# Second attention's scores from the 32 rows of a head, and a router with fewer small VectorE operations

### What is the reference?

```python
# second attention: heads H = 8, DH = 16
qkv = x @ w_qkv + b_qkv
q, k, v = ...                      # (b, H, n, DH)
attn = softmax(einsum('bhqd,bhkd->bhqk', q, k) * C ** -0.5)
out = einsum('bhqk,bhkd->bhqd', attn, v)
t = t + out @ w_out + b_out
# router
logits = einsum('btd,ed->bte', layernorm(t), router_w) + router_b
topk_val, topk_idx = top_k(logits, 2)
weights = softmax(topk_val)
# each token's two experts; y_e is the gated MLP of expert e
out = sum over the two chosen e of weights[e] * y_e(layernorm(t))
```

### What does the change do?

The second attention's projection columns are laid out on chip so that a head owns 32 adjacent rows: 16 for the high part of the queries and 16 for the low part. The keys' high and low parts are written into `k1` directly in that layout, and the scores multiply the 32 rows of one head. The block-diagonal tiles, their clearing on POOL and the eight DMAs per image go. ScalarE writes the rounded queries times a 0/1 column `is_low`, and VectorE then takes `q - that` on all 128 rows. The biases come by 16 DMAs in place of 2, and ScalarE permutes the weights with five copies at the start. In the router the comparison reads the integer indices directly, in one instruction in place of a cast and two; the two products `mine` become one on POOL, and the sum `both` moves to POOL.

```diff
-C0_DMAS, C1_DMAS, F_DMAS = (2 + NCH) * 16, 8 * 16, 16
+C0_DMAS, C1_DMAS, F_DMAS = (2 + NCH) * 16, 22 * 16, 16
-        kst1 = sa_("kst1", [128, 2, 2, TOK], f32r)
-        kbd1 = [sa_(f"kbd1_{p}", [128, 2, 2, 4, TOK], f32r) for p in range(2)]
+        k1 = sa_("k1", [128, 2, 2, 2, TOK], f32r)
# SyncE
-            sp.dma_start(bq1s[:, :], bq1).then_inc(d_c1, 16)
-            sp.dma_start(bk1s[:, :], bk1).then_inc(d_c1, 16)
+            for r in range(4):
+                for t in range(2):
+                    rows, of_head = slice(PAD1 * r + D1 * t, PAD1 * r + D1 * t + D1), slice(64 * t + D1 * r, 64 * t + D1 * r + D1)
+                    sp.dma_start(bq1s[rows, :], bq1[of_head, :]).then_inc(d_c1, 16)
+                    sp.dma_start(bk1s[rows, :], bk1[of_head, :]).then_inc(d_c1, 16)
-                    wait(sp, m_klo, M.j + 1)
-                    for h in range(8):
-                        rows = slice(D1 * h, D1 * h + D1)
-                        sp.dma_start(kbd1[M.par][rows, :, :, h % 4, :].bitcast(f32), kst1[rows, :, :, :].bitcast(f32))\
-                          .then_inc(k1_dma[M.par], 16)
# POOL
-                if X is not None and X.j in (2, 3):
-                    pool.memset(kbd1[X.par][:, :, :, :, :].bitcast(f32), 0.0).then_inc(z_k1, 1)
+                    if n == 3 and K is not None:
+                        pool.wait_ge(q_place, K.j + 1)
+                        wait(pool, q_fin, K.j * 3)
+                        pool.tensor_tensor(mine[:, :, :, :], chose[:, :, :, :],
+                                           place[:, :, :].unsqueeze(1).to_broadcast([128, 2, 2, E]), ALU.mult).then_inc(q_mine, 1)
+                    if n == 6 and L is not None:
+                        pool.wait_ge(q_top, L.j * 3 + 3)
+                        wait(pool, q_a1, L.j)
+                        wait(pool, q_pos, L.j - 1)
+                        pool.tensor_tensor(both[:, L.par, :, :], chose[:, 0, :, :], chose[:, 1, :, :], ALU.add).then_inc(q_both, 1)
# ScalarE, after iteration -1
-                    a.activation(w1s[:, 0:QK1], w1s[:, 0:QK1], ACT.Copy, scale=SCALE1).then_inc(c_w1s, 1)
+                    for k in range(2):
+                        for t in range(2):
+                            a.activation(w1p[:, k * QK1:(k + 1) * QK1].rearrange("p (g r t d) -> p g r t d", g=2, t=2, d=D1)
+                                         [:, :, :, t, :],
+                                         w1s[:, k * QK1:(k + 1) * QK1].rearrange("p (g t r d) -> p g t r d", g=2, t=2, d=D1)
+                                         [:, :, t, :, :], ACT.Copy, scale=(SCALE1, 1.0)[k])
+                    a.activation(w1p[:, 2 * QK1:], w1s[:, 2 * QK1:], ACT.Copy).then_inc(c_w1s, 1)
# VectorE, router
-                        v.tensor_copy(ixf[:, :, :], ix8[:, :, 0:2]).then_inc(q_top, 1)
-                        for k in range(2):
-                            last = v.tensor_tensor(chose[:, k, :, :], iota[:, :].unsqueeze(1).to_broadcast([128, 2, E]),
-                                                   ixf[:, :, k:k + 1].to_broadcast([128, 2, E]), ALU.is_equal)
+                        if K is not None:
+                            v.wait_ge(q_mine, K.j + 1)
+                        v.tensor_tensor(chose[:, :, :, :], iota[:, :].unsqueeze(1).unsqueeze(1).to_broadcast([128, 2, 2, E]),
+                                        ix8[:, :, 0:2].rearrange("p s k -> p k s").unsqueeze(3).to_broadcast([128, 2, 2, E]),
+                                        ALU.is_equal).then_inc(q_top, 1)
-                        v.tensor_tensor(both[:, L.par, :, :], chose[:, 0, :, :], chose[:, 1, :, :], ALU.add).then_inc(q_both, 1)
-                        for k in range(2):
-                            last = v.tensor_tensor(mine[:, k, :, :], chose[:, k, :, :], place[:, :, :], ALU.mult)
# TensorE
-                            pe.wait_ge(k1_dma[Bm.par], Bm.half * 128 + 128)
-                                               q1[:, Bm.par, n // 4, qc * 128:(qc + 1) * 128],
-                                               kbd1[Bm.par][:, part, n // 4, n % 4, :],
+                                               q1[r:r + PAD1, Bm.par, g, qc * 128:(qc + 1) * 128],
+                                               k1[r:r + PAD1, Bm.par, part, g, :],
```

More of the change, by code:

```diff
@@ L144, in hybrid_kernel @@
         bk1s = sb("bk1s", [C, 2])
+        is_low = sb("is_low", [128, 1])
+        bq1l = sb("bq1l", [C, 2])
         bv1s = sb("bv1s", [128, 2])
@@ L167, in hybrid_kernel @@
         ix8 = sb("ix8", [128, 2, 8], u32)
-        ixf = sb("ixf", [128, 2, 2])
         rdel = sb("rdel", [128, 2, 1])
@@ L205, in hybrid_kernel @@
         wvl = sa_("wvl", [C, H0 * D0], f32r)
+        w1p = sa_("w1p", [C, W1COLS])
         w1h = sa_("w1h", [C, W1COLS], f32r)
@@ L293, in hybrid_kernel @@
         d_fw, d_f = sem("d_fw"), sem("d_f")
-        z_half, z_kv, z_k1 = sem("z_half"), sem2("z_kv"), sem("z_k1")
+        z_half, z_kv, z_low = sem("z_half"), sem2("z_kv"), sem("z_low")
         c_w0h, c_w0l, c_wvh, c_wvl, c_w1s, c_w1h, c_w1l, c_bq, c_bias = (
@@ L306, in hybrid_kernel @@
         xt_dma = [sem("xt_dma0"), sem("xt_dma1")]
-        k1_dma = [sem("k1_dma0"), sem("k1_dma1")]
         m_xb, m_o, m_t, m_st, m_ag, m_eps, m_pow, m_tn, m_T, m_hi, m_lo, m_k, m_khi, m_klo, m_q, m_qhi, m_qlo = (
@@ L315, in hybrid_kernel @@
         res_dma = sem("res_dma")
-        q_top, q_d, q_exp, q_both, q_den, q_fin, q_w2, q_a1, q_pos, q_place, q_slot = (
+        q_top, q_d, q_exp, q_both, q_den, q_fin, q_w2, q_a1, q_pos, q_place, q_slot, q_mine = (
             sem(n) for n in ("q_top", "q_d", "q_exp", "q_both", "q_den", "q_fin", "q_w2", "q_a1", "q_pos", "q_place",
-                             "q_slot"))
+                             "q_slot", "q_mine"))
         slot_dma = sem2("slot_dma")
@@ L425, in iteration @@
                     sp.dma_start(res2[:, R.cols(TOK)], t2[:, :, :].rearrange("p s c -> p (s c)")).then_inc(res_dma, 16)
-                if M is not None:
-                    wait(sp, m_klo, M.j + 1)
-                    if M.j < 2:
-                        sp.wait_ge(z_k1, M.j + 1)
-                    for h in range(8):
-                        rows = slice(D1 * h, D1 * h + D1)
-                        sp.dma_start(kbd1[M.par][rows, :, :, h % 4, :].bitcast(f32), kst1[rows, :, :, :].bitcast(f32))\
-                          .then_inc(k1_dma[M.par], 16)
             def after(i):
@@ L632, in iteration @@
                         a.wait_ge(m_k, M.j + 1)
-                        wait(a, k1_dma[(M.par + 1) % 2],
-                             (M.half + M.par) * 128 if M.j > 0 else 0)
+                        wait(a, sb_mm, (M.j - 1) * BU)
                         for g in range(2):
-                            last = a.activation(kst1[:, 0, g, :], pM[:, g * TOK:(g + 1) * TOK], ACT.Identity,
+                            last = a.activation(k1[:, M.par, 0, g, :], pM[:, g * TOK:(g + 1) * TOK], ACT.Identity,
                                                 bias=bk1s[:, g:g + 1])
@@ L662, in iteration @@
                         if M.j == 0:
-                            a.wait_ge(c_bq, 1)
+                            a.wait_ge(z_low, 2)
                         wait(a, sb_mm, (M.j - 1) * BU)
@@ L666, in iteration @@
                             last = a.activation(q1[:, M.par, g, :], pM[:, g * TOK:(g + 1) * TOK], ACT.Identity,
-                                                bias=bq1x[:, g:g + 1])
+                                                scale=is_low[:, 0:1], bias=bq1l[:, g:g + 1])
                         last.then_inc(m_qhi, 1)
@@ L719, in after @@
                     a.wait_ge(d_c1, C1_DMAS)
-                    a.activation(w1s[:, 0:QK1], w1s[:, 0:QK1], ACT.Copy, scale=SCALE1).then_inc(c_w1s, 1)
+                    for k in range(2):
[5 more added lines that the diff above has]
+                    a.activation(w1p[:, 2 * QK1:], w1s[:, 2 * QK1:], ACT.Copy).then_inc(c_w1s, 1)
                     a.wait_ge(c_w1s, 1)
-                    a.activation(w1h[:, :], w1s, ACT.Copy).then_inc(c_w1h, 1)
+                    a.activation(w1h[:, :], w1p[:, :], ACT.Copy).then_inc(c_w1h, 1)
                     a.activation(bq1x[:, :], bq1s[:, :], ACT.Copy, scale=SCALE1).then_inc(c_bq, 1)
@@ L841, in iteration @@
                     if L is not None and n == 4:
-                        v.wait_ge(q_top, L.j * 4 + 1)
+                        v.wait_ge(q_top, L.j * 3 + 1)
                         wait(v, q_exp, L.j)
@@ L848, in iteration @@
                     if L is not None and n == 5:
-                        v.wait_ge(q_top, L.j * 4 + 2)
-                        v.tensor_copy(ixf[:, :, :], ix8[:, :, 0:2]).then_inc(q_top, 1)
-                    if L is not None and n == 6:
-                        v.wait_ge(q_top, L.j * 4 + 3)
-                        for k in range(2):
-                            last = v.tensor_tensor(chose[:, k, :, :], iota[:, :].unsqueeze(1).to_broadcast([128, 2, E]),
```

(38 more changed lines are left out.)

### Where does the old version spend its time?

How to read it: one execution, slowest core, us unless ns; L and a number is a source line. 1 busy time by engine, 2 the same in 40 slices (tenths; PEclk the granted TensorE clock), 3 DMA queues, 4 the chain that set the end, 5 groups by cost and what they waited for, 6 DMA issues and landing times. The chain is left out here.

```text
span 835.2 us, 19818 instructions
## 1 busy us (share of the span) xinstructions
PE 652.2 (78%) x6838; PEld 550.4 (66%) x6838; DVE 537.6 (64%) x1593; ACT 510.3 (61%) x1427; POOL 473.3 (57%) x524
## 2 busy tenths in 40 slices
PE   3787988988988879798888989886753398979820
PEld 2576877776777768677776877665542287868710
DVE  5655767878869777786977868684333355545522
ACT  3545888787867777776776766565540265655510
POOL 6354556557575675756567564655553245555545
PEclk9668999999989998998999989799685599999975
DMA  7002103124031330403224030321722222222248
GB/s 203 12 1 33 22 14 91 20 73 100 12 97 20 86 74 31 102 9 97 35 70 99 11 99 12 93 35 68 204 109 80 61 64 78 77 78 67 67 116 218
DMA packets 54218, 59.26 MB, mean 71 GB/s; under 512 B 10370, under 2 KB 49410, under 8 KB 53602
## 3 DMA queue, kind: packets, MB, share of 16 engines
q1 hardware_dynamic: 44918, 45.65, 21.9%
q0 software_dynamic: 4544, 9.38, 3.3%
q10 hardware_dynamic: 4656, 2.95, 1.3%
HBM read 36.00 MB, written 28.64 MB: 77 GB/s over the span
## 5 line engine op out<-in xcount | busy, mean ns | idle before, releaser
L539 POOL TENSOR_TENSOR pb<-pb,rcb 128x512 f32<-128x512 f32 x128 | 155.5, 1214 | 194.0 <-DVE rcb L829 193.6
L584 POOL DMA_INDIRECT ysl<-yo,dst x78 | 74.6, 957 | 76.5 <-DVE yo L1111 46.0
L1210 PE MATMUL pTB<-ident,pb 128*128 128x128 f32 x512 | 89.5, 303 | 11.7 <-ACT ptb L709 8.2
L695 ACT ACTIVATE pb<-pSB,mxb 128x256 f32<-128x256 f32 x128 | 59.5, 469 | 61.2 <-DVE mxb L937 60.5
L547 POOL TENSOR_TENSOR pa<-pa,rca 128x512 f32<-128x512 f32 x64 | 66.7, 1043 | 31.9 <-DVE rca L1002 31.9
L709 ACT ACTIVATE ptb<-pTB 128x512 f32<-128x512 f32 x128 | 77.0, 601 | 4.8 <-PE pTB L1210 4.0
L695 ACT ACTIVATE pb<-pSA,mxb 128x256 f32<-128x256 f32 x128 | 59.7, 475 | 30.0 <-DVE mxb L937 22.9
L1210 PEld LDWEIGHTS pTB<-ident,pb 128*128 128x128 f32 x512 | 65.1, 155 | 16.1 <-issue 10.2
L937 DVE TENSOR_REDUCE mxb<-pSB 128x2 f32<-128x512 f32 x64 | 43.8, 684 | 47.1 <-PE pSB L1179 24.4
L573 POOL DMA_INDIRECT slots<-rec,slot x64 | 63.1, 986 | 17.6 <-issue 17.1
L1179 PE MATMUL pSB<-kbd,q 128*128 128x256 f32 x256 | 47.5, 310 | 19.7 <-issue 17.8
(11 more groups left out here) (214 smaller groups left out, 1998.0 us busy)
## 6 DMA issues: line engine op xcount, KB each, us to landing
slots<-sel_dram SPq DMA_DIRECT2D x16, 1040.0 KB
kbd<-kst SPq DMA_DIRECT2D x128, 64.0 KB
xt<-slots SPq DMA_DIRECT2D x39, 130.0 KB
xch<-x_ch_dram SPq DMA_DIRECT2D x4, 512.0 KB, 6.9
xt<-x_tok_dram SPq DMA_DIRECT2D x16, 128.0 KB
xch<-t SPq DMA_DIRECT2D x16, 128.0 KB, 2.0
fw<-f_dram SPq DMA_DIRECT2D x1, 2048.0 KB, 9.1
yc<-ysl SPq DMA_DIRECT2D x8, 256.0 KB, 9.3
```

The lines of the kernel that those rows point to most:

```text
L539: pool.tensor_tensor(pb[:, b, :, :], pb[:, b, :, :], rcb[:, b, :].unsqueeze(2).to_broadcast([128, 2, TOK]), ALU.mult).then_inc(sb_nrm, 1)
L584: pool.indirect_dma_start(ysl, bass.IndirectOffsetOnAxis(ap=dst[:, t % YB, n:n + 1], axis=0), yo[:, t % YB, n, :], None).then_inc(y_dma[t ...
L695: last = a.activation(pb[:, b, qc, :], (pSB, pSA)[n % 2][:, qc * TOK:(qc + 1) * TOK], ACT.Exp, bias=mxb[:, b, qc:qc + 1], accum_out=smb[:, ...
L1210: mm = pe.transpose(pTB[:, kc * TOK + qc * 128:kc * TOK + (qc + 1) * 128], pb[:, k % PBUFS, qc, kc * 128:(kc + 1) * 128], ident[:, :])
```

### What were the times without the change?

| | |
|---|---|
| time, median of 3 (us) | 832.95 (832.64 to 833.68) |
| profiled execution (us) | 837.02 |
| its span (us) | 835.2 |
| TensorE matmul busy in the span | 652.2 us, 78% |
| VectorE busy | 537.6 us, 64% |
| ScalarE busy | 510.3 us, 61% |
| POOL busy | 473.3 us, 57% |
| busy from 200 to 300 us: TensorE, VectorE, ScalarE, POOL | 87.44, 78.22, 73.89, 65.71 us |

### What happened to the run time?

Change in run time: +6.0%.

The changed kernel took 883.27 us (median of 10 runs, 877.07 to 886.68); the kernel before, run beside it, took 832.8 us. The ratio is 1.0595 with a 95% interval of 1.0558 to 1.0632.

A forecast was written before the change was run, and what follows sets the result against it. No engine was taken as always the bound: VectorE was 78% busy, idling mostly where an iteration turns. The sum 833 - 34 - 19 + 7 = 787 was set to 790 us, 8 times in 10 between 766 and 815.

The forecast's parts named there:

- 34 us less from VectorE: Images' pipeline: cast, sum and products leave VectorE, 3.2 us per image; two thirds counted over 16 images, 34 us.
- 19 us less from the key DMAs: Turn of an iteration: TensorE's wait for the keys' DMAs and part of the other idling go, 1.2 us per image.
- 7 us more at the start: Before image 0: fourteen more DMA issues, about 0.47 us apart, and longer weight copies delay the start some 7 us.
- The way to a slower kernel that I had named: VectorE's work and DMA wait were slack, turn's idle stays, later start and POOL's operations remain: about 840 us; slower 0.05.
- 93% for faster: Whole kernel: chance 0.93 of being faster by over 0.2%, beside 0.02 for within 0.2%.

### Why was the prediction wrong?

I forecast 790 us from three terms: 34 us less from VectorE, 19 us less from the key DMAs at the turn of an iteration, 7 us more at the start. The kernel took 883.27 us.

- **The missed step, and the main cause: TensorE's clock.** The sum has no term for TensorE: the second attention's score matmuls went from 128 to 32 rows with as many columns, and I took them as unchanged. At full clock that holds: the score matmuls of the two kernels with spread row writes have medians of 278 ns (32 rows) and 282 ns (128 rows).

```profile
L1187 PE MATMUL pSA<-k,q x96: 271/278/383, 215.7 to 402.2; 32*128 32x256 f32 x96
```

```profile
L1187 PE MATMUL pSA<-k,q x100: 278/282/368, 218.4 to 409.9; 128*128 128x256 f32 x100
```

  (Both rows: duration in ns, min/median/max.) The Trainium skill, TensorE: Matmul & The Clock Gate, section "Why this matters for your kernels", says the same: a single matmul over 32 rows takes as long as one over 128. These two rows agree with it, at full clock. But from the first image whose rows POOL writes, TensorE stalls at each turn of an iteration (gaps of 0.42 and 1.07 us in the turn looked at) and its granted clock falls to 0.5. With scores over 128 rows the time at 0.5 was 3.4 to 6.8 us per iteration; with 32 rows it was 12.2 to 17.4 us, though TensorE was busy nearly throughout. That is 88.5 us more at half clock between images 4 and 15, and the kernel lost 44.4 us there. With the scores put back to 128 rows and all else kept, the changed kernel ran at 0.9848 of the kernel before; with 32-row scores put into the kernel before and nothing else, that one ran at 1.0898. The main cause is shown from both sides: the 32-row scores hold the clock at half after each stall. The row writes in a row are needed for it: with POOL's four row writes spread over steps in place of one after the other, the changed kernel, still with 32 rows, had no such stall, no half clock in images 2 to 12 and ran at 0.9652. The Trainium skill, TensorE: Matmul & The Clock Gate, section "HAM oscillation — how this bites in real kernels", tells of a TensorE that falls back to the lower clock at each wait for a DMA and starts the next group of matmuls at it. The traces show the same pattern at each turn, but after gaps of 1.5 us in all, where that section has waits of about 3 to 5 us. I had both levels in the trace of the kernel before and put no term and no rival on them.

- **VectorE, 34 us less: mis-sized, it is about nothing.** The router part put into the kernel before by itself ran at 0.9988 [0.9951, 1.0026], so 1 us. VectorE did lose work, 33.6 us in the span, 2.1 us per image and not 3.2, in part because one small operation, `rden`, went from 0.15 to 1.0 us. But even that work was slack: with the router part alone VectorE is busy 212.15 of 284 us (223.02 in the kernel before) and TensorE 251.47. That it is 78% busy and in order did not put it on the path. The way to a slower kernel that I had named, about 840 us with VectorE's work hidden behind TensorE's, had this point right, but it lacked the clock.

- **The key DMAs, 19 us less: idle time went, but it was worth nothing where the images run full.** I read 17.8 us of idle time before VectorE's first maxima as 3.2 us in each of 5.5 iterations (it lay in six turns, so 3.0 us each) and expected 1.2 us per image back. Two kernels timed together, both with the new router and 128-row scores, tell: one with the key DMAs, one with the new layout and without them. The waits before the maxima fell from 13.4 to 7.9 us over five turns, 1.1 us each, near what I had counted; but waits for the first attention's scores grew by as much (6.2 to 12.3 us), and images 4 to 15 took 386.4 and 386.6 us. In the changed kernel itself the wait stayed at 2.9 us. It fell only when the row writes were spread: 3.6 us before 25 maxima in place of 17.5 before 20.

- **The start, 7 us more: somewhat less.** The bias DMAs took the 6.5 us more that I had counted, but image 0's first output projection came 2.4 us later, and 5.0 us later in the two kernels just named.

- **That the last two terms add up is luck.** With the scores over 128 rows the changed kernel was 12.5 us faster than the kernel before, and 19 less 7 is 12. But the 10 us by which it beat the router part alone (809.9 against 820.33 us) lie, in the traces, ahead of image 4 and behind image 15, where it also spent 10.2 and 15.0 us less at half clock, and not in the turns that I had reckoned with; their cause stays open.

- **Range and chances.** 93% for faster rested on busy times alone, all read at the clock that the kernel before was given. Nothing in them says that the clock stays when the matmuls change.

### What carries over to other kernels?

Where a trace shows granted clocks below full, read a change to the shape of matmuls for what it does to the clock and not only for its columns: here 32 dense rows in place of 128 with 96 rows of zeros came with a kernel 6% slower, and by the row count alone the changed kernel differed by 7.6% (1.0595 against 0.9848). Look for the stall at which the clock falls, too: with POOL's four row writes apart instead of in a row, the same changed kernel went from 1.06 to 0.97 of the kernel before, and the 128-row one to 0.93. And a saving on an engine that is not the busiest is to be tested by itself before it is counted: the whole router part was worth 1 us in 821, within the noise. So is idle time that a change takes away: at the turn 1.1 us per iteration went and came back as another wait.

### What did the runs show of the hardware that was not expected?

- The time at half clock that came with the stall of each turn was 3.4 to 6.8 us per iteration with score matmuls over 128 rows, and 12.0 to 17.4 us with 64 or 32 rows, although TensorE was busy in both. Zeros in the 128-row operand did not matter: with 128 dense rows and with 96 of 128 rows zero it was 54.6 us between images 4 and 15.
- Before the first row write, 32-row scores ran at clock 1.00 as well (image 2 to 4: 31.0 and 32.3 us per iteration, against 31.5 and 32.7 before): fewer rows alone did not make the clock fall there. In the kernel before with 32-row scores it fell once earlier, at 138.8 us for 13.7 us, with the key DMAs at each turn.
- Four indirect row writes in a row on POOL went with gaps of 0.4 to 1.1 us amid one group of TensorE's matmuls in which the program has no wait. Spread over four steps they did not.
- Not every gap brought the clock down. The kernel with spread writes and 128 rows has one of 1.4 us in each iteration, where TensorE waits for VectorE, and stayed at clock 1.00:

```profile
221.32 0.39 PE L1146 MATMUL pM<-t1h,w1h 128*128 128x256 f32 x1 [1.43 <-DVE t1l L988]
```

- Some small VectorE operations of 0.15 us took up to 1.0 us where they met a POOL operation. `rden` took 155 ns before and 1006 ns after, when it came to stand in the place of `both`, which had taken 1012 ns. The timeline of the kernel after shows it begun during POOL's scaling and ended with it, at 319.93 and 319.91 us. Up to 600 us the router's small operations took over 0.45 us 57 times in the kernel before and 25 times in the kernel after, and all 82 times they began during a POOL operation and ended within 0.06 us of its end. Not all kinds do so: the reciprocal `rec` began beside such a scaling, of which 0.8 us were left, and took 0.16 us. That the one holds the other is read from these times; no run tested it.

```profile
318.53 1.38 POOL L539 TENSOR_TENSOR pb<-pb,rcb 128x512 f32<-128x512 f32 x1 [1.36 <-DVE rcb L834]
...
318.93 1.00 DVE L862 TENSOR_SCALAR rden<-rexp 128x2 f32<-128x2 f32 x1
```
